# A macaron block with FP4 feed-forward layers: first x transfer first, a subtraction inside a gate chunk, filled pauses, PSUM maxima, another order for h

## The chip, the cores and the metric

One Trainium2 chip, all 8 cores. Each core computes 512 tokens of one sequence; the second half of a sequence needs the state that the first half leaves, so every core also reads the first 512 tokens. No core waits for another. The metric is the device time of the slowest core, the median of several executions. A core has TensorE (PE, with its weight loads shown as PEld), VectorE (DVE), ScalarE (ACT), GpSimd (POOL) and SyncE (SP), which starts the DMAs here.

## The reference

The block is a half-weighted feed-forward layer, a Mamba layer with an MLP, and the half-weighted feed-forward layer again. Only the first feed-forward layer is touched, on x of shape (4, 1024, 256), with w_gate and w_up (704, 256) and w_down (256, 704):

```
x = x + 0.5 * ffn(layernorm(x), w_gate, w_up, w_down)

def fp4_quant_dequant(x):                 # blocks of 16 along the last dim
    scale = max(max(abs(xb)) / 6, 1e-12)
    idx = searchsorted(_MID, abs(xb / scale))
    return _GRID[idx] * sign(xb) * scale

def fp4_linear(x, w):
    return einsum('bsk,nk->bsn', fp4_quant_dequant(x), fp4_quant_dequant(w))

def ffn(x):
    h = silu(fp4_linear(x, w_gate)) * fp4_linear(x, w_up)
    return fp4_linear(h, w_down)
```

## The kernel before

A core works on 8 tiles of 128 tokens in the first feed-forward layer. The order of all work is written out by hand: PLAN is a list of stages, every engine walks the same list and issues its own part of each stage, and semaphores join them. So an engine's place in the list sets what stands in its queue ahead of what.

**Weights.** There are six weight jobs (0 and 1 gate, 2 and 3 up, 4 and 5 down). For each, DVE takes the maximum magnitude per block of 16 (`amax`, L414) and multiplies by its inverse (`normal`, L435), ACT makes the rounding steps (`magnitude`, L350 and L352), DVE adds (`codes`, L440), POOL subtracts and scales (L452, L455), and PE transposes (L315, `turn_weights`). Every product is made of three matmuls of rounded halves (hi times hi, hi times lo, lo times hi: L308 to L310), so after a transpose ACT copies out the high half (L484), PE subtracts it from the same PSUM bank (L325, `rest_weights`), and ACT copies out what is left, the low half (L489). The rows of x and of h are treated in the same way.

**The queue of SP.** `load_quantized` starts job 0 (one transfer), job 1 (two), the first 256 tokens of x, job 2, the next 256 tokens, and so on. DVE's first look at x (L667, `first_ffn` -4) stands in PLAN behind the first four stages of weight job 0.

**Gate and up products.** They need 1408 columns per tile in three chunks of 512, 512 and 384 columns. For tile 0 the chunks stand alone in PLAN: `first_gate_up` 0, then `first_gate_up` 512 (the second chunk), then `rest_weights` 3 with the two subtractions of job 3, and in `first_ffn` 0 the transposes of tile 1's x, its subtraction and the third chunk. ACT's silu of tile 0 is L701.

**Fills.** `keep_going` puts transposes of the identity matrix on PE whose result nobody reads (L322). There are 14 ahead of the down weights' first turn and 16 ahead of the turn of tile 0's h.

**Scaling.** DVE takes the block maxima of x (L635) and h (L639), multiplies x's by the reciprocal deviation (L644), makes inverse and scale (`scales`, L333, L334, L337), and multiplies (L655 for x, L659 for h). From tile 1 of h on, maxima and inverses lie in unused ends of the gate banks in PSUM; for tile 0 they lie in SBUF (`amax`, `inv`), and its scale is written with an access pattern of two levels (`uneven`).

**The tile loop.** `first_ffn` k (k up to 9) has tile k's gate and up products, the x work of tiles k+1 to k+4, h's quantization for tile k-1 and the turn, down product and residual for tiles k-2 and k-3. PE turns four of six blocks of h (L315), later two more, and ACT copies them out: `h_high` (L744), `h_low` (L749), `h_rest_high` (L754), `h_rest_low` (L759). ACT also makes the magnitudes of x and of h (L344), the low half of x (L764), silu (L701) and x minus its mean (L813). POOL makes h's codes and their scaling (L585, L588). DVE adds the down product to x (`residual`, L920) and takes statistics of the result (`stats`, L1071).

Of the kernel before, what the change touches and what calls it, by code (L numbers as in the profile page):

```python
# [22 lines left out]
BANK = 512  # L23
# [83 lines left out]
def build(nc, x, ln1_w, ln1_b, ln2_w, ln2_b, in_w, conv_w, conv_b, dt_bias, a_log, d_param, norm_w,  # L107
          out_w, fc_w, fc_b, proj_w, proj_b, gate_w, up_w, down_w, carried, out):
    with ExitStack() as top:
# [135 lines left out]
        first_scales = [gu[1][:, 2 * BANK + n:2 * BANK + n + NBH + NBX] for n in (256, 320)]  # L245
        h_turned = (hT_hi, hT_lo), tuple(room[:, :, :].rearrange("p r (t n) -> p (r t) n", n=P)[:, 0:KF, :]
# [80 lines left out]
        def uneven(ap):  # L327

            return ap.rearrange("p (a b) -> p a b", b=4)

        def scales(dve, ch, amax, inv, scale, used=None, sign=-1, by_fives=False):

            ch.done(dve.tensor_scalar(inv, amax, TIE_DOWN / 6.0, SCALE_MIN * TIE_DOWN, ALU.mult, ALU.max))  # L333
            ch.step(dve.reciprocal(inv, inv))  # L334
            if used:
                used()
            dve.tensor_scalar(uneven(scale) if by_fives else scale, amax, sign / 6.0, sign * SCALE_MIN, ALU.mult,  # L337
                              ALU.min if sign < 0 else ALU.max)
            ch.last()
# [52 lines left out]
        def load_quantized(sp):  # L392
            for j, (src, part, at) in enumerate(jobs):
                if j in (2, 3):
                    load_x(sp, j - 2)
# [62 lines left out]
        def turn_weights_pe(pe, j):  # L458
            if 2 * j == EARLY:
                pe.wait_ge(w_lo_ready, EARLY - 1)  # L460
                keep_going(pe, bank_of(EARLY + 1), 14)
            pe.wait_ge(w_row_ready, j + 1)
            for u in (2 * j, 2 * j + 1):
# [8 lines left out]
                elif held[u]:  # L472
                    pe.wait_ge(w_lo_ready, held[u])
# [120 lines left out]
        def ffn_dve(dve, k, first, end, base, others):  # L594
# [33 lines left out]
            if within(k + 1):  # L628
                residual()
            largest, factor = first_scales if base == 0 and not is_h else (amax_ps[odd], inv_ps[odd]) if hi_ > 0 and is_h else (amax[:, :], inv[:, :])  # L630
            if is_h or is_x:
# [5 lines left out]
                if is_h:  # L637
                    dve.wait_ge(gu_used, hi_ + 1)
                    ins = dve.tensor_reduce(largest[:, 0:NBH], blocks(h[:, odd], FP4_BLOCK), AX.X, ALU.max,  # L639
                                            apply_absolute_value=True)  # L640
                if is_x:
# [9 lines left out]
                scales(dve, sch, largest[:, which], factor[:, which], scale[:, odd, which], by_fives=hi_ == 0)  # L651
# [59 lines left out]
        def ffn_act(act, k, first, end, base, others):  # L711
# [79 lines left out]
            if base > 0 and i == base - 1:  # L791
                gate_silu_act(act, k, False)
            if not starting:
                h_low()
            if starting and i < base or within(k + 2) and not starting:
                h_magnitude()
            others(3)
            last_of_first = base == 0 and k == end - 1
            if not last_of_first:
                h_rest_high()  # L800
            if within(k) and k != LAST and not (base > 0 and i == base - 1):
                gate_silu_act(act, k, before(k - 2))
            if last_of_first:
                h_rest_high()
# [23 lines left out]
        def first_x_turn_pe(pe):  # L828
            pe.wait_ge(xq_ready, 1)
# [7 lines left out]
        def first_gate_up_pe(pe, a):  # L837
            if a == 0:
                pe.wait_ge(xlo_ready, 1)
# [3 lines left out]
            gate_up(pe, 0, a)  # L843
# [78 lines left out]
        def ffn_pe(pe, k, first, end, base, others):  # L922
# [45 lines left out]
            def turn_h():  # L968
                if is_i:
# [3 lines left out]
                    elif i == 0:  # L973

                        pe.wait_ge(w_lo_ready, 2 * J)
                        keep_going(pe, hT_ps, 16)
# [19 lines left out]
            if not starting:  # L996
                if not is_k or k == 0:
# [12 lines left out]
            if starting:  # L1010
# [728 lines left out]
        def mlp_end_dve(dve, h):  # L1739
            dve.wait_ge(sum_ready, h + 1)  # L1740
            dve.wait_ge(pj_ready, h + 1)
            for t in range(PAIR):
# [5 lines left out]
        PLAN = [("amax", 0), ("inverse", 0), ("normal", 0), ("magnitude", 0), ("first_ffn", -4), ("amax", 1), ("inverse", 1),  # L1748
# [6 lines left out]
                ("amax", 5), ("inverse", 5), ("turn_weights", 3), ("first_gate_up", BANK), ("rest_weights", 3), ("codes", 4),  # L1755
# [3 lines left out]
        for k in range(2, 6):  # L1759
            PLAN += [("first_ffn", k, {1: [("rest_weights", 5)] if k == 2 else [], 2: [("stats", k - 3)] if k > 2 else [],  # L1760
                                       3: [("low", k - 3)] if k > 2 else [],
# [62 lines left out]
        with nc.Block() as block:  # L1824
# [141 lines left out]
            def _(act):  # L1966
# [5 lines left out]
                def run(stages):  # L1972
                    for what, *n in stages:
# [19 lines left out]
                        elif what == "rest_weights":  # L1993
# [139 lines left out]
```

## Time and profile before

| | |
|---|---|
| median of 3 runs | 250.94 us (250.64 to 251.24) |
| the profiled execution: own time | 250.93 us |
| its span, first to last instruction of the slowest core (core 2) | 249.2 us |
| spans of all cores | 247.3 to 249.2 us |
| PE busy in the span | 207.8 us (83%) |
| DVE, ACT, POOL busy | 75%, 63%, 58% |
| chain that ended last: PE, DVE, ACT, POOL | 48%, 18%, 14%, 11% |

The span is what the trace covers; the profiled execution's own time is 1.7 us more. The chain is followed back from the last instruction: at each step to what released it, or to the instruction before it on its engine. The share of an engine in the chain says more than its busy time, as each stage has another limit. All rows are of core 2 where no other is named, and times of a row count from the span's start.

### The profile page before, as it was taken

Reading aid. Unit: us, or ns where it says so; the run is one execution under the profiler, and the core shown is the slowest. Engines: PE = TensorE matmul, PEld = TensorE weight load, DVE = VectorE, ACT = ScalarE, POOL = GpSimd, SP = SyncE. Lnnn points to the kernel's source line nnn. Section 1 sums busy time; section 2 is a strip of 40 time slices with the busy share of each in tenths; the row PEclk is TensorE's granted clock in tenths of the full one; section 3 lists DMA queues with packets and bytes.
Section 4 is the critical chain, followed back from the end, with each engine's and each line's share of the span. In section 5 each row is a group of like instructions: output and inputs, shape, how many; then the busy total and the mean of one; then the engine's idle time right before and its main releaser. Section 6 shows DMA issues by size and latency. Waiting matters only on the chain.

```text
span 249.2 us, 3763 instructions; the slowest of 8 cores (247.3 to 249.2 us)
## 1 busy us (share of the span) xinstructions
PE 207.8 (83%) x1227; PEld 167.1 (67%) x1227; DVE 187.9 (75%) x408; ACT 158.1 (63%) x344; POOL 143.4 (58%) x209
## 2 busy tenths in 40 slices
PE   0045678899999999799897899999998997999984
PEld 0023458678887799677575536666698997677874
DVE  3798975987898868764979887666956377799851
ACT  2358658647977777859949597662473567545651
POOL 3187874778577885495796746944614122526640
PEclk9999979999999999999999999999999999999999
DMA  5899500000000000000000100000000000000011
GB/s 146 260 321 327 102 0 3 3 0 0 0 3 0 4 0 0 0 4 0 0 0 0 24 0 1 0 4 0 1 3 0 3 0 0 0 4 0 0 44 43
DMA packets 8051, 8.08 MB, mean 32 GB/s; under 512 B 2592, under 2 KB 7200, under 8 KB 8032
## 3 DMA queue, kind: packets, MB, share of 16 engines
q1 hardware_dynamic: 8032, 7.84, 10.7%
q8 instruction: 10, 0.16, 0.3%
q14 instruction: 9, 0.07, 0.1%
HBM read 7.19 MB, written 0.52 MB: 31 GB/s over the span
## 4 chain that ended last, share of the span: by engine, by line
PE 48%; DVE 18%; ACT 14%; POOL 11%; issue 4%; DMA 3%; SPq 1%; DVEq 0%; POOLq 0%; ACTq 0%
PE gu L308 7%; PE gu L310 7%; PE gu L309 7%; POOL hq L585 4%; PE hT_ps L315 4%; POOL hq L588 3%; PE hT_ps L1559 3%; DMA X<-in_L_attn_x 3%; PE gu L315 2%; DVE xs_own L1271 2%; DVE h_room L684 2%; PE xd L308 2%; PE gu L1549 2%; PE xd L310 2%; PE xd L309 2%
## 5 line engine op out<-in xcount | busy, mean ns | idle before, releaser
L308 PE MATMUL gu<-gu_hi,f_xT_hi 128*128 128x512 f32 (+1 forms) x72 | 29.5, 409 | 2.2 <-ACT f_xT_lo L709 1.7
L309 PE MATMUL gu<-gu_lo,f_xT_hi 128*128 128x512 f32 (+1 forms) x72 | 28.0, 389 | 0.0
L310 PE MATMUL gu<-gu_hi,f_xT_lo 128*128 128x512 f32 (+1 forms) x72 | 28.0, 389 | 0.0
L585 POOL TENSOR_TENSOR hq<-h_magic,h_room 128x704 f32<-128x704 bf16 (+1 forms) x12 | 18.0, 1503 | 15.5 <-DVE h_room L684 15.5
L571 POOL TENSOR_TENSOR xq<-x_magic,f_xn 128x256 f32<-128x256 bf16 x12 | 8.3, 690 | 22.6 <-DVE f_xn L674 22.6
L308 PE MATMUL xd<-dn_hi,hT_hi 128*128 128x256 f32 x60 | 18.4, 307 | 1.4 <-ACT hT_lo L759 0.7
L315 PE MATMUL gu<-ident,wq 128*128 128x128 f32 x24 | 5.2, 357 | 16.9 <-POOL wq L455 15.7
L308 PEld LDWEIGHTS gu<-gu_hi,f_xT_hi 128*128 128x128 f32 x72 | 14.1, 195 | 4.4 <-ACT f_xT_lo L709 2.1
L310 PE MATMUL xd<-dn_hi,hT_lo 128*128 128x256 f32 x60 | 16.9, 281 | 0.0
L309 PE MATMUL xd<-dn_lo,hT_hi 128*128 128x256 f32 x60 | 16.9, 281 | 0.0
L588 POOL TENSOR_TENSOR hq<-hq,scale 128x704 f32<-128x704 f32 (+1 forms) x12 | 16.1, 1345 | 0.9
L315 PEld LDWEIGHTS gu<-ident,wq 128*128 128x128 f32 x24 | 4.0, 188 | 17.5 <-issue 15.8
L310 PEld LDWEIGHTS gu<-gu_hi,f_xT_lo 128*128 128x128 f32 x72 | 14.1, 196 | 2.3
L309 PEld LDWEIGHTS gu<-gu_lo,f_xT_hi 128*128 128x128 f32 x72 | 14.2, 197 | 1.3
L617 DVE TENSOR_TENSOR h_room<-h_room,gu 128x704 f32<-128x704 f32 x12 | 10.5, 878 | 3.7 <-ACT h_room L701 3.6
L308 PEld LDWEIGHTS xd<-dn_hi,hT_hi 128*128 128x128 f32 x60 | 11.3, 188 | 2.4 <-ACT hT_lo L759 1.6
L562 POOL TENSOR_TENSOR f_ve<-f_mv,eps 128x1 f32<-128x1 f32 x12 | 2.4, 204 | 17.7 <-DVE f_mv L610 17.7
L452 POOL TENSOR_TENSOR wq<-w_magic,w 128x768 f32<-128x768 bf16 x6 | 9.9, 1656 | 4.5 <-DVE w L440 4.5
L1736 DVE TENSOR_TENSOR d_h_lo<-d_h,d_h_hi 128x256 fp32r<-128x256 f32 x16 | 7.3, 463 | 6.7 <-ACT d_h_hi L1730 6.6
L1271 DVE SCALAR_TENSOR_TENSOR xs_own<-gu,taps,xs_own 128x511 f32<-128x511 f32 (+2 forms) x15 | 11.2, 749 | 0.5
L315 PE MATMUL hT_ps<-ident,hq 128*128 128x128 f32 x56 | 9.4, 278 | 2.6 <-POOL hq L588 1.9
L1271 DVE SCALAR_TENSOR_TENSOR xs_prefix<-gu,taps,xs_prefix 128x511 f32<-128x511 f32 (+2 forms) x15 | 11.2, 746 | 0.4
(358 smaller groups left out, 773.6 us busy)
## 6 DMA issues: line engine op xcount, KB each, us to landing
in_raw<-in_L_attn_in_proj_w SPq DMA_DIRECT2D x1, 1160.0 KB, 11.4
X<-in_L_attn_x SPq DMA_DIRECT2D x4, 256.0 KB, 8.3
fc_raw<-in_L_attn_fc_w SPq DMA_DIRECT2D x1, 1024.0 KB, 15.7
pj_raw<-in_L_attn_proj_w SPq DMA_DIRECT2D x1, 1024.0 KB, 16.9
w<-in_L_ffn_w_down SPq DMA_DIRECT2D x2, 352.0 KB, 8.7
out_raw<-in_L_attn_out_proj_w SPq DMA_DIRECT2D x1, 512.0 KB, 13.5
out_x<-X SPq DMA_DIRECT2D x4, 128.0 KB, 1.7
w<-in_L_ffn_w_gate SPq DMA_DIRECT2D x1, 384.0 KB, 4.1
```

What stands on the lines that cost most here:

```text
L308: pe.matmul(out, w_hi, m_hi, start=start, stop=False, skip_group_check=shared)
L309: pe.matmul(out, w_hi, m_lo, start=False, stop=False, skip_group_check=shared)
L310: return pe.matmul(out, w_lo, m_hi, start=False, stop=stop, skip_group_check=shared)
L315: m = pe.matmul(bank[:, n * P:(n + 1) * P], src, ident[:, :], is_transpose=True, start=(n == 0), stop=False, skip_group_check=True)
L452: pool.tensor_tensor(wq[j % 2][:, :], w_magic[j % 3][:, :], w[j][:, :], ALU.subtract)\
L571: pool.tensor_tensor(xq[:, par], x_magic[:, par], f_xn[:, par], ALU.subtract).then_inc(xcode_ready, 1)
L585: pool.tensor_tensor(hq[:, odd, cols], h_magic[:, odd, cols], h[:, odd, cols], ALU.subtract)\
L588: pool.tensor_tensor(blocks(hq[:, odd, cols], FP4_BLOCK), blocks(hq[:, odd, cols], FP4_BLOCK), spread(scale[:, odd, a // FP4_BLOCK:NBH], F ...
L617: dve.tensor_tensor(h[:, i % 2], g_act[:, i % 2], gu[i % 2][:, F:2 * F], ALU.mult).then_inc(gu_used, 1)
L1271: ins = dve.scalar_tensor_tensor(xs[g][:, ct, back:GT], bank[:, 0:GT - back], taps[:, ct, k:k + 1], xs[g][:, ct, back:GT], ALU.mult, ALU.add)
L1559: m = pe.matmul(yi[:, hd * HD:(hd + 1) * HD], mix[:, hd, :], dtx[:, hd, :], start=False, stop=(hd == NH - 1), skip_group_check=True)
L1736: dve.tensor_tensor(d_h_lo[:, q % RING, :], d_h[:, q % RING, :], d_h_hi[:, q % RING, :].bitcast(F32), ALU.subtract).then_inc(d_hlo_ready, 1)
```

## The change

It has these parts:

- **Queue of SP, and PLAN's start.** x's first transfer goes ahead of weight job 0. `first_ffn` -4 becomes the first stage, so DVE's statistics of x's first tile come ahead of the first weight maximum.
- **Subtraction inside a gate chunk.** The two subtractions of weight job 3 go between the first and the last three matmuls of the second gate chunk of tile 0. ACT's part keeps its place, under the name `low_weights`. The subtraction of tile 1's x moves behind the third chunk.
- **Fills.** New: 12 ahead of the first turn of x, 6 ahead of the first gate chunk, 6 ahead of job 3's second turn. Fewer: 8 for 14, 10 for 16.
- **Maxima in PSUM.** Tile 0's maxima and inverses move into a gate bank (`h0_scales`); its scale is written plainly.
- **Order in the tile loop.** On ACT, h's magnitude comes ahead of the low copy, and silu ahead of `h_rest_high`. On DVE, the residual comes behind the two maxima, and `stats` of tiles 0 to 2 behind h's codes.

```diff
+        h0_scales = [gu[0][:, BANK + n:BANK + n + NBH + NBX] for n in (0, 64)]
...
-        def scales(dve, ch, amax, inv, scale, used=None, sign=-1, by_fives=False):
+        def scales(dve, ch, amax, inv, scale, used=None, sign=-1):
...
-            dve.tensor_scalar(uneven(scale) if by_fives else scale, amax, sign / 6.0, sign * SCALE_MIN, ALU.mult,
+            dve.tensor_scalar(scale, amax, sign / 6.0, sign * SCALE_MIN, ALU.mult,
...
-                if j in (2, 3):
-                    load_x(sp, j - 2)
+                if j in (0, 3):
+                    load_x(sp, j // 3)
...
-                keep_going(pe, bank_of(EARLY + 1), 14)
+                keep_going(pe, bank_of(EARLY + 1), 8)
...
+                    if u == EARLY - 1:
+                        keep_going(pe, xd, 6)
                     pe.wait_ge(w_lo_ready, held[u])
...
-            if within(k + 1):
+            early_residual = within(k + 1) and base == 0
+            if early_residual and not is_h:
                 residual()
-            largest, factor = first_scales if base == 0 and not is_h else (amax_ps[odd], inv_ps[odd]) if hi_ > 0 and is_h else (amax[:, :], inv[:, :])
+            largest, factor = first_scales if base == 0 and not is_h else h0_scales if hi_ == 0 else (amax_ps[odd], inv_ps[odd]) if is_h else (amax[:, :], inv[:, :])
...
+                    if early_residual:
+                        residual()
...
+            if starting and i < base or within(k + 2) and not starting:
+                h_magnitude()
             if not starting:
                 h_low()
-            if starting and i < base or within(k + 2) and not starting:
-                h_magnitude()
             others(3)
-            last_of_first = base == 0 and k == end - 1
-            if not last_of_first:
-                h_rest_high()
             if within(k) and k != LAST and not (base > 0 and i == base - 1):
                 gate_silu_act(act, k, before(k - 2))
-            if last_of_first:
-                h_rest_high()
+            h_rest_high()
...
         def first_x_turn_pe(pe):
+            keep_going(pe, hT_ps, 12)
...
             if a == 0:
+                keep_going(pe, gu[0], 6)
...
-            gate_up(pe, 0, a)
+            gate_up(pe, 0, a, None if a == 0 else lambda: rest_weights_pe(pe, 3))
...
-                        keep_going(pe, hT_ps, 16)
+                        keep_going(pe, hT_ps, 10)
...
-                if not is_k or k == 0:
+                if not is_k:
                     rest_x()
...
-            if starting:
+            if starting or k == 0:
                 rest_x()
...
-        PLAN = [("amax", 0), ("inverse", 0), ("normal", 0), ("magnitude", 0), ("first_ffn", -4), ("amax", 1), ("inverse", 1),
+        PLAN = [("first_ffn", -4), ("amax", 0), ("inverse", 0), ("normal", 0), ("magnitude", 0), ("amax", 1), ("inverse", 1),
...
-                ("amax", 5), ("inverse", 5), ("turn_weights", 3), ("first_gate_up", BANK), ("rest_weights", 3), ("codes", 4),
+                ("amax", 5), ("inverse", 5), ("turn_weights", 3), ("first_gate_up", BANK), ("low_weights", 3), ("codes", 4),
...
-            PLAN += [("first_ffn", k, {1: [("rest_weights", 5)] if k == 2 else [], 2: [("stats", k - 3)] if k > 2 else [],
-                                       3: [("low", k - 3)] if k > 2 else [],
+            PLAN += [("first_ffn", k, {1: [("rest_weights", 5)] if k == 2 else [], 3: [("stats", k - 3), ("low", k - 3)] if k > 2 else [],
```

PE before, from the end of tile 0's second gate chunk (wq is a quantized weight row, xq a quantized x row, gu, xd and hT_ps are PSUM banks):

```order
L310 MATMUL gu<-gu_hi,f_xT_lo 128x512
L325 MATMUL hT_ps<-gu_hi,minus_ident 128x320
L325 MATMUL gu<-gu_hi,minus_ident 128x320
L315 MATMUL xd<-ident,xq 128x128 x2
L325 MATMUL xd<-f_xT_hi,minus_ident 128x256
L308 MATMUL gu<-gu_hi,f_xT_hi 128x384
```

PE after, behind the third matmul of the same chunk:

```order
L326 MATMUL hT_ps<-gu_hi,minus_ident 128x320
L326 MATMUL gu<-gu_hi,minus_ident 128x320
L309 MATMUL gu<-gu_hi,f_xT_hi 128x512
L310 MATMUL gu<-gu_lo,f_xT_hi 128x512
L311 MATMUL gu<-gu_hi,f_xT_lo 128x512
L316 MATMUL xd<-ident,xq 128x128 x2
L309 MATMUL gu<-gu_hi,f_xT_hi 128x384
```

The two weight subtractions stand inside the chunk now, and the turn of tile 1's x is followed by the third chunk at once.

ACT before, tile 2 of the loop:

```order
L729 ACTIVATE f_xT_hi<-xd 128x256
L744 ACTIVATE hT_hi<-hT_ps 128x512
L764 ACTIVATE f_xT_lo<-xd 128x256
L344 ACTIVATE x_magic<-f_xn 128x256
L749 ACTIVATE hT_lo<-hT_ps 128x512
L344 ACTIVATE h_magic<-gu 128x704
L754 ACTIVATE hT_hi<-hT_ps 128x256
L701 ACTIVATE h_room<-gu 128x704
L813 ACTIVATE f_xn<-X,f_mv 128x256
L759 ACTIVATE hT_lo<-hT_ps 128x256
```

ACT after, the same tile:

```order
L731 ACTIVATE f_xT_hi<-xd 128x256
L746 ACTIVATE hT_hi<-hT_ps 128x512
L766 ACTIVATE f_xT_lo<-xd 128x256
L341 ACTIVATE x_magic<-f_xn 128x256
L341 ACTIVATE h_magic<-gu 128x704
L751 ACTIVATE hT_lo<-hT_ps 128x512
L703 ACTIVATE h_room<-gu 128x704
L756 ACTIVATE hT_hi<-hT_ps 128x256
L811 ACTIVATE f_xn<-X,f_mv 128x256
L761 ACTIVATE hT_lo<-hT_ps 128x256
```

h's magnitude has gone ahead of the first low copy, and silu (into h_room) ahead of the second high copy.

DVE before, from the first statistics of a result, in `first_ffn` 3, to the scaling in `first_ffn` 4:

```order
L1071 BN_STATS stats<-X 128x6
L1073 BN_AGGR mv<-stats 128x2
L359 TENSOR_SCALAR h_magic<-h_magic 128x704
L684 TENSOR_TENSOR h_room<-h_magic,gu 128x704
L610 BN_AGGR f_mv<-f_stats 128x2
L617 TENSOR_TENSOR h_room<-h_room,gu 128x704
L920 SCALAR_TENSOR_TENSOR X<-xd,X 128x256
L635 TENSOR_REDUCE gu<-f_xn 128x16
L639 TENSOR_REDUCE gu<-h_room 128x44
L644 TENSOR_SCALAR gu<-gu,f_rstd 128x16
```

DVE after, the same piece:

```order
L356 TENSOR_SCALAR h_magic<-h_magic 128x704
L686 TENSOR_TENSOR h_room<-h_magic,gu 128x704
L1071 BN_STATS stats<-X 128x6
L1073 BN_AGGR mv<-stats 128x2
L609 BN_AGGR f_mv<-f_stats 128x2
L616 TENSOR_TENSOR h_room<-h_room,gu 128x704
L635 TENSOR_REDUCE gu<-f_xn 128x16
L639 TENSOR_REDUCE gu<-h_room 128x44
L920 SCALAR_TENSOR_TENSOR X<-xd,X 128x256
L646 TENSOR_SCALAR gu<-gu,f_rstd 128x16
```

The residual (into X) stands behind both maxima and the statistics behind h's codes, right ahead of the next h product.

## Rows read from the trace of the kernel before

**Rows 1.** DVE from the start, timeline: start us, duration us, engine, line, operation, out<-in, shape.
```profile
4.88 0.96 DVE L414 TENSOR_REDUCE gu<-w 128x48 f32<-128x768 f32 x1 [3.16 <-DMA w<-in_L_ffn_w_gate]
...
8.90 0.43 DVE L667 BATCH_NORM_STATS2 f_stats<-X 128x6 f32<-128x256 f32 x1 [1.31 <-DMA X<-in_L_attn_x]
9.24 0.94 DVE L414 TENSOR_REDUCE gu<-w 128x48 f32<-128x768 f32 x1
...
11.30 0.94 DVE L440 TENSOR_TENSOR w<-w_magic,gu 128x768 f32<-128x768 bf16 x1
```

**Rows 2.** DMA list, 0 to 30 us: tensor, queue, count, KB, us from issue to landing.
```profile
w<-in_L_ffn_w_gate SPq DMA_DIRECT2D x1, 64.0 KB, 4.4
```

**Rows 3.** The chain that ended last, 0 to 60 us: start, us, what.
```profile
27.66 0.43 PE gu L309
...
54.11 0.23 PE gu L309
```

**Rows 4.** PE's waits, 14 to 54 us: releaser, us in total, times, longest.
```profile
PE xd L315 <- POOL xq L573: 3.3, 1, 3.3
PE gu L308 <- ACT f_xT_lo L709: 1.7, 1, 1.7
PE gu L315 <- ACT gu_lo L489: 1.3, 1, 1.3
```

**Rows 5.** Core 2, busy us of PE, PEld, DVE, ACT, POOL; then granted clock.
```profile
34.00:35.00 1.00, 1.00 (x4) 0.81 (x4) 0.95 (x2) 0.48 (x2) 0.97 (x1) 0.50 0.00 0
```

**Rows 6.** The same stretch on core 0.
```profile
34.00:35.00 1.00, 1.00 (x7) 0.82 (x6) 0.94 (x3) 0.00 (x0) 1.00 (x1) 1.00 0.00 0
```

**Rows 7.** ACT around the first two gate chunks, timeline as in Rows 1.
```profile
30.42 0.87 ACT L484 ACTIVATE gu_hi<-gu 128x384 fp32r<-128x384 f32 x2 [0.36 <-PE gu L315]
...
37.00 0.44 ACT L489 ACTIVATE gu_lo<-hT_ps 128x320 fp32r<-128x320 f32 x1 [2.39 <-PE hT_ps L325]
...
37.65 0.39 ACT L729 ACTIVATE f_xT_hi<-xd 128x256 fp32r<-128x256 f32 x1
...
40.74 0.74 ACT L701 ACTIVATE h_room<-gu 128x704 f32<-128x704 f32 x1
```

**Rows 8.** PE around the second gate chunk and ahead of tile 0's h.
```profile
33.79 0.78 PE L308 MATMUL gu<-gu_hi,f_xT_hi 128*128 128x512 f32 x1
...
37.03 0.38 PE L315 MATMUL xd<-ident,xq 128*128 128x128 f32 x2
...
50.94 1.97 PE L322 MATMUL hT_ps<-ident 128*128 128x128 f32 x16 [0.24 <-ACT dn_lo L489]
```

**Rows 9.** DVE: scaling of tile 0 (two rows) and of tile 1 (two).
```profile
43.44 0.97 DVE L644 TENSOR_SCALAR amax<-amax,f_rstd 128x16 f32<-128x16 f32 x1
...
45.97 0.47 DVE L655 SCALAR_TENSOR_TENSOR f_xn<-f_xn,f_rstd,inv 128x256 f32<-128x256 f32 x1
...
51.64 0.23 DVE L644 TENSOR_SCALAR gu<-gu,f_rstd 128x16 f32<-128x16 f32 x1
...
52.74 0.48 DVE L655 SCALAR_TENSOR_TENSOR f_xn<-f_xn,f_rstd,gu 128x256 f32<-128x256 f32 x1
```

**Rows 10.** PE in a tile of the loop, timeline.
```profile
61.43 0.63 PE L315 MATMUL hT_ps<-ident,hq 128*128 128x128 f32 x4 [0.17 <-POOL hq L588]
...
66.36 0.28 PE L310 MATMUL xd<-dn_hi,hT_lo 128*128 128x256 f32 x1
66.87 0.38 PE L308 MATMUL xd<-dn_hi,hT_hi 128*128 128x256 f32 x1 [0.23 <-ACT hT_lo L759]
...
69.63 0.63 PE L315 MATMUL hT_ps<-ident,hq 128*128 128x128 f32 x4 [0.17 <-POOL hq L588]
```

**Rows 11.** ACT in the same tile, timeline.
```profile
63.19 0.41 ACT L344 ACTIVATE x_magic<-f_xn 128x256 bf16<-128x256 f32 x1
...
64.33 0.75 ACT L344 ACTIVATE h_magic<-gu 128x704 bf16<-128x704 f32 x1
...
65.39 0.75 ACT L701 ACTIVATE h_room<-gu 128x704 f32<-128x704 f32 x1
```

More of the change, by code:

```diff
@@ L325, in subtract @@
             return pe.matmul(bank, minus_ident[:, :], hi, start=False, stop=True, skip_group_check=True)
-        def uneven(ap):
-            return ap.rearrange("p (a b) -> p a b", b=4)
-        def scales(dve, ch, amax, inv, scale, used=None, sign=-1, by_fives=False):
+        def scales(dve, ch, amax, inv, scale, used=None, sign=-1):
             ch.done(dve.tensor_scalar(inv, amax, TIE_DOWN / 6.0, SCALE_MIN * TIE_DOWN, ALU.mult, ALU.max))
@@ L650, in ffn_dve @@
                     dve.wait_ge(hq_ready, k - 2)
-                scales(dve, sch, largest[:, which], factor[:, which], scale[:, odd, which], by_fives=hi_ == 0)
+                scales(dve, sch, largest[:, which], factor[:, which], scale[:, odd, which])
                 sch.close()
@@ L1992, in run @@
                             h_rest_act(act, *n)
-                        elif what == "rest_weights":
+                        elif what in ("rest_weights", "low_weights"):
                             rest_weights_act(act, *n)
```

## The prediction

> **What bounds the kernel now.** I read the DMA list and DVE's timeline for the first weights, the chain of waits up to 60 us, PE's waits in the same stretch, then the timelines of ACT, PE and DVE around tile 0 and in one tile of the loop. Behind the first feed-forward layer nothing is changed, so its end is the only thing that can move the rest.
>
> Up to the first turn of h no engine is the bound. The work is a zigzag over weight jobs, and the path changes engine at nearly every step. It begins with a transfer: DVE, whose first weight maximum began at 4.88, stands idle for 1.31 us until x's first transfer, started as the fourth, lets it begin its statistics at 8.90; the second maximum begins at 9.24 and the first codes at 11.30 [rows 1]. PE waits for POOL's x row for 3.3 us, for ACT's low half of x for 1.7 us and for a low half of weights for 1.3 us [rows 4]. In its first gate chunk a 512-column matmul follows the last after 0.43 us, in the loop after 0.23 [rows 3]: 512 columns in 0.43 us are 1.2 GHz, in 0.23 us the other level, 2.4 GHz. During the second gate chunk core 2 was granted 0.50, core 0 had 1.00 [rows 5, 6]. So the slowest core runs both chunks of tile 0 at the low level, and the second fall came after the 1.3 us pause. ACT then sits idle for 2.39 us until the subtraction behind the second chunk is done [rows 7].
>
> In the tile loop a tile takes 69.63 - 61.43 = 8.20 us [rows 10]. PE stops twice in it, 0.23 us ahead of the last third of the down product and 0.17 us ahead of the turn of h [rows 10]. PE is close to its own bound there, so only these pauses are to be had.
>
> **The change, part by part.**
>
> *x first.* Between job 0's steps and the second maximum DVE lost 1.31 us of idle time and 9.24 - 8.90 = 0.34 us of statistics, 1.65 us in all [rows 1]. With x there first, both lie ahead of the first weight maximum, in time in which DVE waits for weights anyway. It is not all won. Job 0's weights are second in the queue now, and I put their landing 0.6 us later (256 KB more ahead of them). Job 1 becomes the third and fourth transfer. Its last piece, third to be completed before, started at 1.80 and landed after 4.4 us, at 6.2 [rows 2]; x's, the fourth, with 960 KB up to its end, landed at 8.9 [rows 1], and job 1's end is the fourth now. If job 1 lands at 8.9, DVE's second maximum begins there and gains 0.35 us; if it is there by 8.15, the gain is the 1.65 less the 0.6, 1.05 us. I take **0.5 us**, nearer to the row with the same bytes. All later steps up to the first gate chunk hang on these codes and shift alike.
>
> *Fills ahead of x's turn and of the first chunk.* Of 12 and 6 dummy transposes, each costs 0.21 us at the low level (half the speed of the 16 that took 1.97 us at the high one [rows 8]): 2.6 and 1.3 us, in pauses of 3.3 and 1.7 us [rows 4], so they delay nothing. If they bring the clock up, the first chunk's six matmuls take 6 x 0.20 = 1.2 us less. Of that, ACT can use little, as it waits only 0.36 us for the next turn of weights [rows 7] and has x's magnitude ahead of it; with something from faster transposes earlier I take **0.5 us**. If they bring nothing it is 0.
>
> *Subtraction inside the second chunk.* Before, the high half of tile 1's x was copied at 37.65, though PE's turn, begun at 37.03, was over at 37.41: ACT had two low halves of weights in front, which waited for the subtraction behind the chunk [rows 7, 8]. Now these copies lie beside the chunk's last three matmuls. By order alone that is 37.65 - 37.41 = 0.24 us. The rest is the clock: the chunk began at 33.79 [rows 8]; at the high level its six matmuls and two subtractions take some 1.4 us less. So the step is worth 0.24 us with the clock low throughout, 0.85 with the first three matmuls low, 1.6 with it high. A quicker first chunk leaves PE with more time to stand still ahead of the second (its work there is only two turns, two subtractions and the new six fills), and a fall is what came after such a pause on core 2. With eight cores and the slowest counting, I take a value between the first two, **0.6 us**. From the copy to tile 0's silu at 40.74 ACT has no pause [rows 7], so silu moves by as much. The x subtraction that moves behind the third chunk and the two shorter fills lie where PE waits for ACT or POOL anyway. If that cover went, each dummy costs 0.12 us.
>
> *Maxima in PSUM.* Tile 0's scaling took 45.97 - 43.44 = 2.53 us, tile 1's, with the same instructions on PSUM, 52.74 - 51.64 = 1.10 [rows 9]. That is **1.4 us**, directly on the path: L655 feeds ACT's magnitude of x, DVE's codes, POOL and the first turn of h. POOL, next in line, had some 1.4 us to spare there, so nothing new stands ahead.
>
> *Order in the loop.* h's magnitude started at 64.33 behind the low copy, and x's magnitude ended at 63.60 [rows 11], so it can start 0.7 us earlier. DVE's codes and POOL's row for the turn follow: POOL must first do its x row, which leaves 0.5 us, more than the 0.17 us pause. The two pauses hold PE up by more than they show: in a run a matmul follows after 0.12 us, while 66.36 to 66.87 is 0.51 [rows 10], so 0.39 for the first, and 0.30 for the second by the same overlap. Against this stand two new ones. The low copy, now behind the magnitude, ends some 0.15 us after PE wants the bank; the second high copy, now behind silu, which began at 65.39 [rows 11] and holds ACT for 0.65 us, comes 0.2 us late for PE's subtraction. Net 0.35 us in each of four tiles (k = 2 to 5); in the seventh silu's new place costs 0.2 with nothing to win. Together **1.2 us**; with the pauses as shown and not as reckoned it is 0. The residual behind the maxima costs nothing: DVE waited there for the down product, and fills that wait with the maxima; PE's next turn of x, which needs the bank, is half a microsecond later still.
>
> Sum: 0.5 + 0.5 + 0.6 + 1.4 + 1.2 = 4.2 us off the profiled execution's own 250.93 us (249.2 us of span and 1.7 around it), which is the median of 250.94 within 0.01: **246.7 us**.
>
> **A rule that speaks against the fills.** What the rows show: all of PE's work ahead of the first chunk was transposes and subtractions, and the chunk still ran at 1.2 GHz [rows 3]; but there were the pauses of 3.3 and 1.7 us in between [rows 4]. Ahead of tile 0's h, a run of 16 dummies at 0.12 us each [rows 8] stands before matmuls at 0.23 us [rows 3], so transposes at least did not let the clock fall. The Trainium skill (TensorE: Matmul & The Clock Gate, Part 4: PE-mode transpose) says that transposes do not bring the engine to its full rate in the way that other matmuls do; by that rule the sum would be the second rival's. Rows can't decide it, the pauses being there in both readings.
>
> **The rivals.**
>
> 1. *The clock stays high through both chunks on all cores* (core 0's second chunk did, without the new fills [rows 6]). Then the third term is 1.6 instead of 0.6: 245.7 us. Against it: PE's work between the chunks becomes less.
> 2. *The fills do nothing for the clock.* The second term is 0, the third 0.24: 0.85 us less, 247.6 us.
> 3. *The new waits eat the loop's gain,* or the clock falls once more ahead of the turn of tile 0's h, where 10 dummies stand for 16 and the row comes later than PE: minus 1.2 us, 247.9 us.
> 4. *The weights come late.* If job 0 is held up by x's transfer as x was by the weights, and job 1 lands at 10.3 or later, the first term turns into a loss of 1.1 us: 248.3 us.
> 5. *Slower.* The loop is PE's. If shorter chunks leave pauses after which the clock falls and stays low inside the loop, a tile costs 0.20 us more for each of twelve 512-column matmuls, half as much for eighteen of 256 and some for the rest, about 5 us. Nine tenths of a tile at 1.2 GHz, on any core, and the 4.2 us are gone; one and a half tiles give 250.9 + 3.3 = 254 us. Against it: in the loop PE had no pause above 0.23 us [rows 10].
> 6. *The change doesn't do what it says,* as when x's transfer lands no earlier and ACT's path is held by something else: 250.9 us.
>
> **How the numbers follow.** The forecast has a chance of 0.42, the rivals 0.20, 0.15, 0.10, 0.06, 0.04 and 0.03. The low end takes the first rival with 1.05 us for x, 245.2; the high end is rival 4, which also covers 2 and 3: 248.3. Beyond lie the last two and the corners in which two terms fail at once. A measurement of this kernel tells about 0.2% from no change, 0.5 us: faster by more than that 0.93, within it 0.03, slower 0.04.
>
> **What would show it.** x first: the first codes at about 10.8 instead of 11.30. Fills: the second matmul of the first chunk 0.23 us behind the first. The chunk: granted clock in the stretch of the second chunk, and ACT's 2.39 us wait gone. PSUM: L646 at 0.23 us, 1.1 us from there to L657. The loop: 7.85 us from turn to turn. Most likely wrong are the clock terms and the landing of job 1; the prediction fails as a whole if the path ahead of the first h turn is held by an engine that I have with room, POOL before all.

## The result and the profile after

The changed kernel takes **247.30 us** (median of 4 runs, 246.56 to 248.58), the kernel before beside it 251.09 (250.64 to 252.0): ratio 0.9856, 95% interval 0.9834 to 0.9878. The forecast was 246.7, the range 245.2 to 248.3. The profiled execution took 247.56 us; its spans go from 243.5 to 245.8 us, and core 3 is the slowest. Now and then an execution of a kernel, whichever it is, takes 14 to 18 us longer at a lower granted clock on one die or both; times and spans from here on leave such executions out.

Where the time went is best seen on all eight cores, since the slowest is another one each time. The table cuts the profiled spans at three events: DVE's first codes, the first turn of h on PE and the fifth. Each column counts from the event before it, and each number is the mean of eight cores.

| us | to the first codes | to the first turn of h | four tiles | behind them | span |
|---|---|---|---|---|---|
| before | 10.87 | 41.42 | 32.77 | 163.28 | 248.34 |
| after | 11.05 | 38.67 | 31.29 | 163.60 | 244.61 |
| difference | +0.18 | -2.75 | -1.48 | +0.32 | -3.73 |

The first column is a loss where a gain of 0.5 us was forecast. DVE's timeline on core 3 (columns as in [rows 1]) shows how:

```profile
3.74 0.43 DVE L669 BATCH_NORM_STATS2 f_stats<-X 128x6 f32<-128x256 f32 x1 [2.02 <-DMA X<-in_L_attn_x]
7.22 0.96 DVE L411 TENSOR_REDUCE gu<-w 128x48 f32<-128x768 f32 x1 [3.06 <-DMA w<-in_L_ffn_w_gate]
...
9.84 0.95 DVE L411 TENSOR_REDUCE gu<-w 128x48 f32<-128x768 f32 x1
...
11.91 0.94 DVE L437 TENSOR_TENSOR w<-w_magic,gu 128x768 f32<-128x768 bf16 x1
```

x is there at 3.74, and the 1.31 us of idle time and the statistics between the two maxima are gone: the second maximum follows 2.62 us after the first, against 9.24 - 4.88 = 4.36 in [rows 1]. But the first maximum has moved from 4.88 to 7.22. Its weights land late behind x; over eight cores it begins at 6.31 on the mean, before at 4.59. In the DMA list job 0's transfer of 384 KB took 4.1 us from issue to landing on core 2 before, and the 64 KB piece that completes job 1 took 4.4 [rows 2]; on core 3 they now take 5.9 and 7.0:

```profile
w<-in_L_ffn_w_gate SPq DMA_DIRECT2D x1, 384.0 KB, 5.9
...
w<-in_L_ffn_w_gate SPq DMA_DIRECT2D x1, 64.0 KB, 7.0
```

PE's waits up to the first h (as in [rows 4]), core 3. Of the 3.3 us for x's row 1.6 are left, as dummies stand in the rest; the wait for a low half of weights (1.3) has left the list; that for the low half of x has grown from 1.7 to 2.1, since the work ahead of it got faster:

```profile
PE gu L309 <- ACT f_xT_lo L711: 2.1, 1, 2.1
PE xd L316 <- POOL xq L572: 1.6, 1, 1.6
```

PE's timeline on the same core shows the turn of x, the start of the first gate chunk and the start of the second:

```profile
22.41 0.44 PE L316 MATMUL xd<-ident,xq 128*128 128x128 f32 x2 [1.58 <-POOL xq L572]
...
27.95 0.63 PE L310 MATMUL gu<-gu_lo,f_xT_hi 128*128 128x512 f32 x1
28.38 0.63 PE L311 MATMUL gu<-gu_hi,f_xT_lo 128*128 128x512 f32 x1
...
34.91 0.40 PE L310 MATMUL gu<-gu_lo,f_xT_hi 128*128 128x512 f32 x1
35.15 0.40 PE L311 MATMUL gu<-gu_hi,f_xT_lo 128*128 128x512 f32 x1
```

In the two chunks the clock went the other way round than the forecast's case. x's turn takes 0.44 us on seven cores (0.69 on all without the new fills, below), so the engine had risen to 2.4 GHz by then. Around the wait of 2.1 us it fell again, and the first chunk's matmuls are 0.43 us apart here, as in [rows 3]. The same wait did not bring that fall everywhere: on core 2 it is 2.14 us, and the chunk's matmuls come 0.23 to 0.24 us apart from the start. The second chunk, granted 0.50 on core 2 before [rows 5], has them 0.23 to 0.24 us apart on all eight cores, but for the step behind its first matmul (0.34) and the one with the two subtractions in it (0.53). The granted clock of core 3 (columns as in [rows 5]) says the same:

```profile
25.00:26.00 1.00, 0.22 (x3) 0.00 (x0) 0.93 (x3) 0.97 (x2) 0.92 (x2) 1.00 0.91 250
...
28.00:29.00 1.00, 1.00 (x4) 0.81 (x3) 0.93 (x5) 0.00 (x0) 1.00 (x1) 0.50 0.47 92
...
34.00:35.00 1.00, 1.00 (x7) 0.69 (x6) 0.90 (x2) 1.00 (x4) 0.17 (x1) 1.00 0.00 0
```

ACT's wait of 2.39 us [rows 7] is gone; the copy of tile 1's x waits for its turn and for nothing else, and silu follows without a pause. Its timeline, core 3:

```profile
36.80 0.38 ACT L731 ACTIVATE f_xT_hi<-xd 128x256 fp32r<-128x256 f32 x1 [0.29 <-PE xd L316]
...
39.88 0.74 ACT L703 ACTIVATE h_room<-gu 128x704 f32<-128x704 f32 x1
```

The scaling on DVE (two rows for tile 0, as in [rows 9]) takes 43.69 - 42.58 = 1.11 us, where it took 2.53:

```profile
42.58 0.23 DVE L646 TENSOR_SCALAR gu<-gu,f_rstd 128x16 f32<-128x16 f32 x1
...
43.69 0.48 DVE L657 SCALAR_TENSOR_TENSOR f_xn<-f_xn,f_rstd,gu 128x256 f32<-128x256 f32 x1
```

In the loop a tile takes 66.60 - 58.79 = 7.81 us, before 8.20 [rows 10], and no wait stands ahead of the turn of h. PE's timeline also shows the price: the subtraction for h's rest begins 0.31 us behind the matmul ahead of it instead of 0.12, because ACT's copy at 62.88 now stands behind silu.

```profile
58.79 0.60 PE L316 MATMUL hT_ps<-ident,hq 128*128 128x128 f32 x4
...
63.00 0.28 PE L311 MATMUL xd<-dn_hi,hT_lo 128*128 128x256 f32 x1
63.31 0.39 PE L326 MATMUL hT_ps<-hT_hi,minus_ident 128*128 128x256 f32 x1
...
66.60 0.60 PE L316 MATMUL hT_ps<-ident,hq 128*128 128x128 f32 x4
```

```profile
60.83 0.75 ACT L341 ACTIVATE h_magic<-gu 128x704 bf16<-128x704 f32 x1
61.47 0.60 ACT L751 ACTIVATE hT_lo<-hT_ps 128x512 fp32r<-128x512 f32 x1
62.23 0.76 ACT L703 ACTIVATE h_room<-gu 128x704 f32<-128x704 f32 x1 [0.15 <-PE gu L311]
62.88 0.38 ACT L756 ACTIVATE hT_hi<-hT_ps 128x256 fp32r<-128x256 f32 x1
```

### The profile page after: what moved, and what is told of

Read it like the earlier page. It is cut to its first block, busy times and chain, and to the rows that moved or that the text cites. A ratio compares the mean times of both kernels' runs of the same rounds, so it can differ in the third digit from the quotient of the medians.

```text
span 245.8 us, 3787 instructions; the slowest of 8 cores (243.5 to 245.8 us)
## 1 busy us (share of the span) xinstructions
PE 208.4 (85%) x1239; PEld 167.5 (68%) x1239; DVE 186.3 (76%) x408; ACT 158.6 (64%) x344; POOL 143.1 (58%) x209
## 4 chain that ended last, share of the span: by engine, by line
PE 56%; DVE 18%; ACT 12%; POOL 6%; issue 4%; DMA 2%; SPq 0%; DVEq 0%; POOLq 0%; ACTq 0%
PE gu L309 9%; PE gu L311 8%; PE gu L310 8%; PE hT_ps L316 4%; PE hT_ps L1559 3%; PE xd L309 3%; PE xd L311 2%; DMA w<-in_L_ffn_w_gate 2%; PE xd L310 2%; PE hT_ps L326 2%; DVE xs_own L1271 2%; PE gu L316 2%; PE gu L1549 2%; ACT h_room L703 1%; PE gu L326 1%
## 5 line engine op out<-in xcount | busy, mean ns | idle before, releaser
L310 PE MATMUL gu<-gu_lo,f_xT_hi 128*128 128x512 f32 (+1 forms) x72 | 27.5, 382 | 0.0
L311 PE MATMUL gu<-gu_hi,f_xT_lo 128*128 128x512 f32 (+1 forms) x72 | 27.5, 382 | 0.0
L310 PEld LDWEIGHTS xd<-dn_lo,hT_hi 128*128 128x128 f32 x60 | 11.3, 189 | 0.0
```

The lines of the kernel that those rows point to most:

```text
L310: pe.matmul(out, w_hi, m_lo, start=False, stop=False, skip_group_check=shared)
L311: return pe.matmul(out, w_lo, m_hi, start=False, stop=stop, skip_group_check=shared)
```

## The experiments

Every kernel is the changed kernel with the edit shown. The ratio is that to the kernel before, with its 95% interval. Since the parts are worth little more than such an interval, the table adds the mean of all eight cores' spans over all runs of a kernel, and the stages of its profiled execution as above. The kernel before has a mean span of 248.0 to 248.3 in the three sets of runs. No run undoes the two shortened fills or the new place of the x subtraction.

| kernel | us | ratio | mean span, runs | first codes | to first h | four tiles |
|---|---|---|---|---|---|---|
| changed | 247.30 | 0.9856 (0.9834 to 0.9878) | 244.51, 4 | 11.05 | 38.67 | 31.29 |
| x_behind | 247.69 | 0.9855 (0.9829 to 0.9882) | 244.39, 6 | 10.60 | 38.38 | 31.31 |
| x_second | 246.74 | 0.9837 (0.9807 to 0.9867) | 243.74, 6 | 10.23 | 38.55 | 31.30 |
| no_new_fills | 248.95 | 0.9918 (0.9904 to 0.9932) | 245.77, 5 | 10.85 | 39.65 | 31.31 |
| no_x_fill | 247.54 | 0.9852 (0.9822 to 0.9881) | 244.62, 4 | 10.98 | 38.68 | 31.30 |
| no_chunk_fill | 248.46 | 0.9895 (0.9871 to 0.9919) | 245.57, 5 | 10.96 | 39.41 | 31.30 |
| more_fill | 247.67 | 0.9859 (0.9829 to 0.9888) | 244.46, 6 | 10.73 | 38.26 | 31.29 |
| sub_behind | 247.89 | 0.9883 (0.9867 to 0.9899) | 244.80, 4 | 10.64 | 38.91 | 31.30 |
| sbuf_maxima | 249.29 | 0.9930 (0.9903 to 0.9957) | 246.34, 3 | 11.59 | 40.15 | 31.30 |
| loop_before | 248.52 | 0.9908 (0.9892 to 0.9924) | 245.84, 5 | 10.93 | 38.93 | 32.77 |
| silu_behind | 248.73 | 0.9908 (0.9879 to 0.9938) | 244.72, 6 | 11.05 | 38.60 | 31.64 |
| best1 | 247.00 | 0.9856 (0.9834 to 0.9879) | 243.80, 5 | 10.18 | 38.62 | 31.64 |
| best2 | 246.00 | 0.9799 (0.9773 to 0.9825) | 243.19, 4 | 9.97 | 38.22 | 31.07 |

**Where x stands in the queue.** Two kernels; in both, `("first_ffn", -4)` goes back behind `("magnitude", 0)` at PLAN's start.

```diff
 x_behind
-                if j in (0, 3):
-                    load_x(sp, j // 3)
+                if j in (2, 3):
+                    load_x(sp, j - 2)
 x_second
-                if j in (0, 3):
+                if j in (1, 3):
```

> The changed kernel with SP's queue and the head of PLAN put back (x's first transfer fourth, its statistics behind job 0's maxima and normal); all else stays changed. Theory: x first won nothing, since job 0's weights landed 1.6 us later for the 1.65 us that DVE no longer stops. Then the first codes of the eight cores are at about 10.9 in the mean (11.05 changed, 10.87 before) and the time is 247.0 to 247.4 us, 0.985 of before, the same as the changed kernel within 0.1%. Rival, as the prediction had it: x first is worth 0.5 us or more, then 247.8 to 248.4 us.

> The changed kernel, but x's first transfer started second, behind job 0's only transfer, and its statistics where they were before the change, behind job 0's steps. Theory (a transfer holds up those behind it, so job 0 should stay first and x should only be there 2.7 us later): job 0 lands at 4.1 to 5.0 as before, DVE does not stop for x, the first codes come at 9.6 to 10.5 in the mean, and the time is 246.0 to 246.8 us, 0.980 to 0.984 of before. Rival: the bytes of job 0, x and job 1 bound the start whatever their order, first codes at 10.9 and 247.3 us.

Putting x back costs nothing that shows: the ratio is the changed kernel's, and the mean span is 0.12 us shorter. With x second, the first codes come at 10.23, and at 10.13 on the mean of the 24 cores of the three kernels that have it so; with x first at 10.98 (72 cores of nine kernels), with x fourth at 10.74 (16 cores). The mean span is 0.77 us shorter with x second, as the codes are 0.82 sooner; the ratios alone do not part it from the changed kernel.

**The fills.** Four kernels: none of the three new ones; without the 12 ahead of x's turn; without the 6 inside the second chunk's run-up; 18 for 6 ahead of the first chunk.

```diff
 no_new_fills: all three; no_chunk_fill: these alone
-                    if u == EARLY - 1:
-                        keep_going(pe, xd, 6)
 no_x_fill
-            keep_going(pe, hT_ps, 12)
 more_fill
-                keep_going(pe, gu[0], 6)
+                keep_going(pe, gu[0], 18)
```

> The changed kernel without the three new runs of dummy transposes (12, 6 and 6); the two shortened runs stay short. Theory: the fills brought the clock up at x's turn on seven of eight cores and kept it up in the second gate chunk on all; without them the first chunk's matmuls follow at 0.43 us on all cores and the second chunk's on about half, the slowest core loses 0.5 to 1.3 us: 247.8 to 248.6 us. Rival (transposes do nothing for the clock, or what they bring is lost in ACT's queue): 247.3 us, 0.9856 of before.

> Only the twelve dummy transposes ahead of x's first turn are left out; the six ahead of the first gate chunk and the six inside the second stay. The theory (the twelve raise TensorE's clock early and it falls again in the pauses behind them, in the first gate chunk; on the few cores where x's turn still ran low, both chunks ran high): x's turn takes 0.69 us on all cores, but from the first codes to the first turn of h 38.4 us pass on at least six cores, none near 39.0; the time is 246.6 to 247.0 us, ratio 0.983 to 0.985. The rival (the twelve are what the fills gain): the first chunk runs at the low clock as without any new fill, 39.2 to 40.5 us from codes to h; the time is 248.3 to 248.9 us, ratio 0.990 to 0.992.

> Only the six dummy transposes inside the second gate chunk's run-up (ahead of the last early turn of weights) are left out. The theory (they are what kept the second chunk at the high clock on all cores): the second chunk starts or runs low on three or more cores, 39.0 to 39.5 us from codes to the first turn of h there; the time is 247.9 to 248.3 us, ratio 0.988 to 0.990. The rival (ScalarE's copy was waited for there anyway and the clock is held by the work around it): 247.3 us, ratio 0.985 to 0.987.

> The changed kernel with eighteen instead of six dummy transposes ahead of the first gate chunk, where TensorE waited 2.1 us for the low part of x with the clock falling. The theory (the pause lets the clock fall): the first chunk's products come 0.23 us apart on at least six cores, codes to h takes 38.2 to 38.4 us there, and the time is 246.6 to 246.9 us, ratio 0.983 to 0.984. The rival (the fill ends behind x's low part and delays the chunk, or the clock falls in the second chunk instead, for 0.5 to 0.9 us): 247.3 to 247.9 us, ratio 0.985 to 0.988.

Together the fills are worth 39.65 - 38.67 = 0.98 us up to the first h, and 1.26 in the mean span (248.95 us is more than that theory's 248.6). Most of it is the six inside the second chunk's run-up: without them 39.41, 0.74 us more, and in every one of its 40 core records the mean granted clock is below 0.997. Here is core 3 of that kernel, PE's timeline and then the windows:

```profile
32.08 0.91 PE L316 MATMUL gu<-ident,wq 128*128 128x128 f32 x3 [1.27 <-ACT gu_lo L486]
32.63 0.78 PE L309 MATMUL gu<-gu_hi,f_xT_hi 128*128 128x512 f32 x1
33.21 0.63 PE L310 MATMUL gu<-gu_lo,f_xT_hi 128*128 128x512 f32 x1
33.63 0.63 PE L311 MATMUL gu<-gu_hi,f_xT_lo 128*128 128x512 f32 x1
```

```profile
33.00:34.00 1.00, 1.00 (x3) 0.78 (x3) 1.00 (x3) 0.44 (x1) 1.00 (x1) 0.50 0.00 0
```

On this core the wait of 1.3 us for a low half of weights [rows 4] is back, and the second chunk starts at the low level, as it did on core 2 before. The second chunk starts low on five of eight cores, which need 39.6 to 40.1 us from codes to h, more than the theory's 39.5. Four of the five wait 1.3 us and one 0.7; core 7 waits 1.2 and stays high, so the wait alone does not settle it.

The twelve ahead of x's turn are worth nothing that shows: x's turn goes back from 0.44 to 0.69 us, and the first h comes 38.68 after the codes instead of 38.67. My theory for that kernel fell: the first chunk still ran low, wholly or in part, on five cores. The six ahead of the first chunk were not taken out alone; 0.24 us are left for them. Eighteen instead of six ahead of the first chunk did what six could not. Core 0:

```profile
23.49 2.13 PE L323 MATMUL gu<-ident 128*128 128x128 f32 x18
26.43 0.50 PE L309 MATMUL gu<-gu_hi,f_xT_hi 128*128 128x512 f32 x1 [0.82 <-ACT f_xT_lo L711]
26.77 0.40 PE L310 MATMUL gu<-gu_lo,f_xT_hi 128*128 128x512 f32 x1
27.00 0.40 PE L311 MATMUL gu<-gu_hi,f_xT_lo 128*128 128x512 f32 x1
```

Both chunks run at 2.4 GHz on all eight cores, which need 38.22 to 38.37 us from codes to h; the changed kernel needs 38.22 to 39.03. So with most of the pause filled the first fall does not come, on any core. That the pause is enough to bring it is not shown: cores 2 and 4 of the changed kernel start the chunk at the high level behind the same wait. The time did not follow: the profiled execution had a mean span of 243.89 us (0.32 us of the gain is an earlier landing, codes at 10.73), but over all six runs it is 244.46, and the ratio is that of the changed kernel. What gave the 0.4 us back in the other runs stays open.

**The subtraction's place.** Job 3's subtractions behind the second chunk again:

```diff
-            gate_up(pe, 0, a, None if a == 0 else lambda: rest_weights_pe(pe, 3))
+            gate_up(pe, 0, a)
```

> The changed kernel with the two subtractions of weight job 3 put back behind the whole second gate chunk. Theory: with the clock high in that chunk the step is worth only the two low copies that stood ahead of the high copy of tile 1's x, 0.3 us: 247.6 us, 0.9865 to 0.987 of before. Rival: the 2.39 us for which ACT waited there come back in full: 248.5 us or more, 0.990 and up.

Worth 38.91 - 38.67 = 0.24 us up to h and 0.29 in the mean span. From the second chunk's start to h, on cores with that chunk high, it is 16.65 instead of 16.36, 0.29 too: the price by order alone, not that with a clock term. The ratio, 0.9883, lies between theory and rival; the stages speak for the theory.

**The maxima's place.** Tile 0's maxima, inverses and scale as before, in SBUF:

```diff
-            largest, factor = ... else h0_scales if hi_ == 0 else ...
+            largest, factor = ... (amax_ps[odd], inv_ps[odd]) if hi_ > 0 and is_h else (amax[:, :], inv[:, :])
```

> The first h tile's maxima and factors lie in SBUF again, with before's separate layout of the scales; everything else as in the changed kernel. The theory (the maxima's place was worth 1.4 us, all on the path that sets the end): VectorE's chain from the first maximum of h to the codes takes 2.5 us again instead of 1.1, and the time is 247.3 + 1.4 = 248.7 us, ratio to the kernel before 0.991. The rival (the time was hidden, TensorE or ScalarE being late there anyway): under 0.5 us, ratio 0.986 to 0.988.

Up to h 40.15 instead of 38.67, 1.48 us; from the second chunk's start to h, on cores with that chunk high, 17.77 instead of 16.36, 1.41 us. (Its mean span holds a later landing, too: codes at 11.59.) DVE on core 2, then POOL on the same core:

```profile
42.73 0.98 DVE L650 TENSOR_SCALAR amax<-amax,f_rstd 128x16 f32<-128x16 f32 x1
...
43.74 0.19 DVE L334 TENSOR_SCALAR inv<-amax 128x60 f32<-128x60 f32 x1
...
44.41 0.94 DVE L338 TENSOR_SCALAR scale<-amax 128x60 f32<-128x60 f32 x1
45.27 0.47 DVE L661 SCALAR_TENSOR_TENSOR f_xn<-f_xn,f_rstd,inv 128x256 f32<-128x256 f32 x1
```

```profile
42.00 1.68 POOL L453 TENSOR_TENSOR wq<-w_magic,w 128x768 f32<-128x768 bf16 x1
43.75 1.54 POOL L456 TENSOR_TENSOR wq<-wq,w_scale 128x768 f32<-128x768 f32 x1
```

The two slow DVE instructions (0.98 and 0.94 us) work on 16 and 60 columns. They end at 43.71 and 45.35, where POOL's instructions end at 43.68 and 45.29; on all eight cores the ends lie so, 0.03 to 0.06 us apart. Between them a `tensor_scalar` on the same 60 columns in SBUF, begun at 43.74 just ahead of POOL's second instruction, took 0.19 us. The Trainium skill (SBUF — State Buffer, "Who interferes with whom") says that VectorE and GpSimd share one pair of SBUF ports, that a `tensor_scalar` on SBUF can be among the instructions that take it, and that the one that comes second waits for the other's whole instruction. The ends of the slow rows agree with it. The same instruction on PSUM took 0.23 us (at 42.58 in the changed kernel, above) while POOL worked from 41.85 to 43.51. So the 1.4 us were not PSUM's speed but a wait for POOL.

**The loop.** The whole order as before; then only `h_rest_high` ahead of silu again; then that with x second.

```diff
 silu_behind (loop_before: also h's magnitude behind the low copy, DVE's residual and stats as before)
+            last_of_first = base == 0 and k == end - 1
+            if not last_of_first:
+                h_rest_high()
             if within(k) and k != LAST and not (base > 0 and i == base - 1):
                 gate_silu_act(act, k, before(k - 2))
-            h_rest_high()
+            if last_of_first:
+                h_rest_high()
```

> ScalarE's and VectorE's order inside the loop over tiles, with the plan's place of the tiles' statistics, as in the kernel before; the first h as in the changed kernel. The theory (the order is worth 0.38 us for each of three or four tiles, less 0.4 given back behind): the turns of h come 8.2 us apart again instead of 7.83, and the time is 247.3 + 1.1 = 248.4 us, ratio 0.990. The rival (the first h moved the tiles' period too, or what follows the loop takes the gain): no difference, 247.3 us, ratio 0.9856.

> Of the changed kernel only one step goes back: ScalarE copies the rest of h's high part ahead of the silu, the last tile of the first stretch excepted. The theory (silu ahead of that copy costs TensorE 0.19 us in each tile, as its wait for hT_hi in front of the last third shows): the period falls from 7.83 to about 7.65 us, the time to 246.4 us, ratio 0.982. The rival (the silu is what releases VectorE's and GpSimd's work for the next tile, so that a later silu moves the wait to the next turn of h): the period stays or rises to 8.0, the time is 247.3 to 248 us, ratio 0.985 to 0.989.

> As silu_behind, and x's first transfer is queued second, behind the first of the weights, with VectorE's work on it behind the first maximum, as in x_second. The theory (the first codes of the weights come 0.6 us sooner with x second, and silu costs as in silu_behind): 245.8 to 246.4 us, ratio 0.980 to 0.982. The rival (neither moves what ends last): 247.3 us, ratio 0.985.

loop_before gives the four tiles their 32.77 us back and the stretch behind them its 163.29: the order is worth 1.48 - 0.31 = 1.17 us. silu_behind takes it apart, and my theory for it fell: 248.73 us where 246.4 was expected. The subtraction's 0.19 us goes away, but the other pause of before is back. PE on core 0:

```profile
62.46 0.39 PE L309 MATMUL xd<-dn_hi,hT_hi 128*128 128x256 f32 x1 [0.23 <-ACT hT_lo L761]
64.88 0.60 PE L316 MATMUL hT_ps<-ident,hq 128*128 128x128 f32 x4
...
72.87 0.60 PE L316 MATMUL hT_ps<-ident,hq 128*128 128x128 f32 x4
```

From this turn to the next it is 72.87 - 64.88 = 7.99 us; the four tiles of this core take 8.05, 7.98, 7.99 and 7.60. Silu's new place gains 0.2 us in each of three tiles and loses 0.2 in the fourth and 0.4 behind it, where an undisturbed core needs 163.2 and the changed kernel 163.6. By the stages its net worth is nothing, and the 1.2 us are the earlier magnitude and DVE's order together, which no run separates. best1 says the same by the spans: its mean of 243.80 is x_second's 243.74, with nothing from silu, and its 247.00 us missed the theory's 245.8 to 246.4. The time of the slowest core says more for silu's new place: silu_behind has 0.9908 against the changed kernel's 0.9856, intervals just apart, while the mean spans differ by 0.2 us. In its profile two cores, the slowest among them, have the late fall of the clock described at the end. Whether silu's place makes that fall more frequent is not shown; best1, with silu in the same place, has 0.9856.

**Put together.** best2 has x second, the 18 dummies, and silu ahead of the copy in the first stretch's tiles except in step k = 5.

```diff
+            silu_first = base == 0 and k != 5
+            if not silu_first:
+                h_rest_high()
             ...
-            h_rest_high()
+            if silu_first:
+                h_rest_high()
```

> Three edits on the changed kernel: x's first transfer second, as in x_second; eighteen dummies ahead of the first gate chunk, as in more_fill; ScalarE's silu ahead of the copy of h's rest only where that made the tiles' period shorter (the tiles before the sixth), and behind it from there on. The theory: 0.5 us from the earlier codes, 0.3 to 0.6 us from the clock on the slowest core, 0.2 to 0.4 us from the order at the end of the first stretch: 246.0 us, ratio 0.980, between 245.7 and 246.4. The rival (only x_second's part is real): 246.7 us, ratio 0.983 to 0.984.

246.00 us (245.88 to 246.55), and its interval ends below the changed kernel's: it is faster than that kernel and than the one before. All eight cores need 38.20 to 38.24 us from codes to h. The order at the end of the stretch gave 31.29 - 31.07 = 0.22 us; the 163.6 behind it stayed. Against the text above, the edit puts silu back in step k = 5 alone, and step k = 6 kept silu ahead (in k = 7 it stands ahead in the kernel before, too). With k = 6 put back as well, silu_behind needs 163.2 there; that step alone was not tried.

## Why the prediction came out as it did

- *x first, +0.5 us.* Wrong in sign; this step failed. I put job 0's landing 0.6 us later; it was 1.7 (6.31 - 4.59). Job 1, on whose landing the working turned, does not bind: on core 3 the second maximum follows the first by DVE's own 2.62 us. The codes came 0.18 us later on the mean, 0.61 on the slowest cores (11.91 against 11.30). Rival 4 had job 0 held up by x, but asked for a late job 1 beside it.
- *Fills, +0.5 us, and the clock's case.* The size was too small and the place wrong. I gave the 12 and 6 a quicker first chunk and let the second run partly low; the first ran low on most cores, the second high on all, and the six that I had named only in passing brought 0.74 of the 0.98 us. The working spoke of a second fall on core 2; but before the change x's turn took 0.69 us and the first chunk's matmuls were 0.43 us apart on all eight cores, so the engine had not risen by then and there was no first fall. Rival 1's condition came half true. Rival 2 fell: without the fills the kernel is slower, 0.9918 against 0.9856, intervals apart. Twelve dummy transposes brought x's turn from 0.69 to 0.44 us, and 18 kept the first chunk at 0.23 us. The Trainium skill (TensorE: Matmul & The Clock Gate, Part 4: PE-mode transpose) says that transposes do not engage the full rate; by it the sum would have been that rival's, and these runs differ from it. One price in the working does not follow from its row: half the speed of 1.97 us for 16 dummies is 0.25 us each, not 0.21. Twelve took 2.76 us on core 6, where they ran low, and still fitted into the pause.
- *Subtraction inside the chunk, +0.6 us.* Mis-sized: 0.24 to 0.29, the low bound. The clock's part of it belonged to the fills. That both terms together, 1.1, come near the measured 0.98 + 0.24 = 1.22 us is luck: one was half its size, the other more than twice.
- *Maxima in PSUM, +1.4 us.* 1.41 to 1.48. All of it was on the path, as the working said.
- *Loop, +1.2 us.* 1.48 - 0.32 = 1.16 between the two kernels, 0.37 a tile against 0.35, and 0.2 to 0.4 late behind it. Rival 3's new waits are there at their price and do not eat the gain. Ahead of tile 0's h PE now waits 1.0 us for POOL's row behind the 10 dummies (core 3), and the clock held: the matmuls behind it are 0.23 us apart.
- *Sum.* 4.2 us forecast. On the mean of eight cores 3.73, between the slowest cores 249.2 - 245.8 = 3.4, between the medians 251.09 - 247.30 = 3.8. What is missing is the x term. The parts (x from the table, the others as undone one at a time) add up to 3.6 to 3.7 of the 3.73 us, so little is left for what no run undid.

## What to carry to other kernels

Moving a transfer ahead moves every other one behind: work out when the *first* consumer's data land, not only those of the one that waits; here the second place gave the earliest codes. Put dummies into the pause directly ahead of the work that must run fast: twelve in front of an earlier short step were worth nothing that shows, while six in the pause ahead of the second chunk and eighteen in the one ahead of the first kept the high level. And when a short instruction takes 0.9 us, look at which engine's instruction ends in the same moment.

## What the runs showed of the hardware

**A granted clock of 1.00 does not say that the engine has risen.** Core 0 of no_x_fill: the matmuls of the first chunk come 0.42 to 0.43 us apart, the low level, and the window reads 1.00. PE's timeline, then the window:

```profile
27.52 0.63 PE L311 MATMUL gu<-gu_hi,f_xT_lo 128*128 128x512 f32 x1
27.95 0.63 PE L309 MATMUL gu<-gu_hi,f_xT_hi 128*128 128x512 f32 x1
28.37 0.63 PE L310 MATMUL gu<-gu_lo,f_xT_hi 128*128 128x512 f32 x1
```

```profile
28.00:29.00 1.00, 1.00 (x4) 0.81 (x3) 1.00 (x3) 0.64 (x2) 0.92 (x2) 1.00 0.45 18
```

Only a fall after a first rise shows in that column (0.50 above): on none of the 112 cores of the 14 profiles does it read less before the first rise. A core without any such fall, as core 0 before [rows 6], can have run its first chunk at the low level. Early in a run the level is read from the distance of matmuls.

**A fall between 97 and 101 us decides some runs.** Ahead of it PE waits twice for 0.69 us at the end of the first stretch, in the kernel before as after. On 8 of the 112 profiled cores (none of the 16 of the kernel before and the changed one) the clock then falls for about 3 us, and the stretch behind the fifth turn takes 164.7 to 165.3 us instead of 163.2 to 163.9; in five profiles that core was the slowest. Core 6 of best2:

```profile
96.00:97.00 1.00, 0.89 (x7) 0.69 (x7) 0.97 (x4) 0.73 (x2) 0.68 (x1) 1.00 0.00 0
97.00:98.00 1.00, 1.00 (x6) 1.00 (x6) 0.97 (x2) 0.76 (x3) 0.92 (x2) 0.50 0.00 0
```

Why it hits one core and not its neighbour is open, and a fill in those two waits was not tried.
